# A four-layer scan tower and a mixture of experts on one core: tower work reordered, identity products added in front of late waits

## What was changed

In the tower, GpSimd makes the scale of the rows between the two low halves of the convolution instead of after them. TensorE turns the rows before the last of the three u and v products instead of after it. Beta's products no longer stand in one block between output product and sums, but in three parts before, between and after z products; they write to `TP[0]` instead of `MM[3]`, and VectorE adds them after the scan. In the mixture, `warm` adds products of the identity with itself, whose result nobody reads, ahead of waits of TensorE.

```diff
--- before.py
+++ after.py
@@ -217,7 +217,7 @@
         def add_beta(dv, l):
 
             ub = pc[:, l, 0, UB:UB + 3]
-            return dv.tensor_tensor(ub, MM[3][:, 8:11], ub, ALU.add)
+            return dv.tensor_tensor(ub, TP[0][:, 0:3], ub, ALU.add)
 
         def low_w(dv, k, l):
 
@@ -315,6 +315,9 @@
                     pl.wait_ge(s["pe_c"], 2 * (i - 1))
                 hi, lo = uchi[:, p], uclo[:, p]
                 pl.tensor_tensor(lo, uc[:, p, 0, :], hi[:, 0, :].bitcast(F32), ALU.subtract).then_inc(s["dv_uclo"], 1)
+                if i:
+                    pool_rs(i + 2)
+                    pl.wait_ge(s["pl_nb"], i + 3)
                 pl.wait_ge(s["dv_uclo"], 2 * i + 1)
                 pl.tensor_tensor(hi[DB:P, 1, :], uc[0:DB, p, 1, :], hi[0:DB, 1, :].bitcast(F32), ALU.subtract).then_inc(s["dv_uclo"], 1)
                 pl.wait_ge(s["dv_uclo"], 2 * i + 2)
@@ -324,7 +327,6 @@
                 if i:
                     low_gate(i)
                     low_conv(i)
-                    pool_rs(i + 2)
                 else:
                     low_conv(i)
                     low_gate(i)
@@ -812,8 +814,6 @@
                     k = i - 2
                     kc = k % NC
                     dv.wait_ge(s["ac_y"], k + 1)
-                    if c == 2 and l + 1 < LAYERS:
-                        add_beta(dv, l + 1).then_inc(s["dv_phi"], 1)
                     dv.wait_ge(s["bou"], k + 1)
                     for t in range(TPC):
                         dv.wait_ge(s["pe_o"], 2 * k + t // 2 + 1)
@@ -852,6 +852,8 @@
                                                 scalar=pc[r, k // NC, h, BCM:BCM + 1], in1=hs[r, h, :, 1:],
                                                 op0=ALU.add, op1=ALU.mult).then_inc(s["dv_hc"], 1)
                 if c == 2 and l + 1 < LAYERS:
+                    dv.wait_ge(s["pe_ph"], 3 + l)
+                    add_beta(dv, l + 1).then_inc(s["dv_phi"], 1)
                     low_w(dv, "u", l + 1)
                 if c == 3 and l + 1 < LAYERS:
                     low_w(dv, "z", l + 1)
@@ -894,20 +896,22 @@
                     r = pe.transpose(TP[h][0:PH[h], t * P:(t + 1) * P], xn[:, j % 2, t, h * P:h * P + PH[h]], ident[:])
                 r.then_inc(s["pe_t"], 1)
 
-        def pe_beta(pe, l):
-            pe.wait_ge(s["dw_u"], 16 * (l + 1))
-            for n, c in enumerate((UA, UV, VA)):
-                for h in range(H2):
-                    r = pe.matmul(MM[3][:, 8 + n:9 + n], wst["u"][0:PH[h], h, c], pc[0:PH[h], l, h, B_:B_ + 1],
-                                  start=(h == 0), stop=(h == 1))
+        def pe_beta(pe, l, n):
+            for h in range(H2):
+                r = pe.matmul(TP[0][:, n:n + 1], wst["u"][0:PH[h], h, (UA, UV, VA)[n]], pc[0:PH[h], l, h, B_:B_ + 1],
+                              start=(h == 0), stop=(h == 1))
             return r
 
         @block.tensor
         def _(pe):
             pe.wait_ge(s["ld_c"], 16)
-            pe_beta(pe, 0).then_inc(s["pe_ph"], 1)
+            pe.wait_ge(s["dw_u"], 16)
+            for n in range(3):
+                r = pe_beta(pe, 0, n)
+            r.then_inc(s["pe_ph"], 1)
             pe.wait_ge(s["ident_ok"], 2)
             pe.wait_ge(s["pads"], 3)
+            pe.wait_ge(s["lo_wu"], 1)
             pe_tr(pe, 0)
             for i in range(STEPS + 2):
                 l, c, p = i // NC, i % NC, i % 2
@@ -921,11 +925,14 @@
                         pe.wait_ge(s["dv_inp"], 2 * (i - 1))
                     five(pe, MM[0][:], *wu, UA, *x).then_inc(s["pe_u"], 1)
                     five(pe, MM[1][:], *wu, UV, *x).then_inc(s["pe_u"], 1)
+                if c == 3 and l + 1 < LAYERS:
+                    pe.wait_ge(s["dv_phi"], 5 + l)
+                if i <= STEPS:
+                    pe_tr(pe, i + 1)
+                if i < STEPS:
                     if i >= 2:
                         pe.wait_ge(s["dv_hc"], 2 * (i - 2) + 1)
                     five(pe, MM[2][:], *wu, VA, *x).then_inc(s["pe_v"], 1)
-                if i <= STEPS:
-                    pe_tr(pe, i + 1)
                 if i == 0:
                     pe.wait_ge(s["dv_phi"], 2)
                     for h in range(H2):
@@ -954,8 +961,6 @@
                                  sghi[:, k % 3], sglo[:, k % 3], slice(t * P, (t + 1) * P), rows=True)
                         if t % 2:
                             r.then_inc(s["pe_o"], 1)
-                    if c == 2 and l + 1 < LAYERS:
-                        pe_beta(pe, l + 1)
                     sums((2, 3)).then_inc(s["pe_y"], 1)
                 if i == STEPS + 1:
                     pe_keys(pe, 1)
@@ -972,12 +977,19 @@
                     five(pe, MM[0][:], *z, BZ, *x).then_inc(s["pe_bz"], 1)
                     if k >= 1:
                         pe.wait_ge(s["ac_y"], k)
-                    if c == 2 and l + 1 < LAYERS:
-                        pe.wait_ge(s["dv_phi"], 5 + l)
+                    beta = c == 2 and l + 1 < LAYERS
+                    if beta:
+                        pe.wait_ge(s["dw_u"], 16 * (l + 2))
+                        pe.wait_ge(s["dv_hlo"], 2 * (i + 2))
+                        pe_beta(pe, l + 1, 0)
                     five(pe, MM[3][:], *z, ZA, *x).then_inc(s["pe_z"], 1)
+                    if beta:
+                        pe_beta(pe, l + 1, 1)
                     if i < STEPS:
                         pe.wait_ge(s["ac_sig"], 2 * i + 1)
                     five(pe, MM[1][:], *z, BA, *x).then_inc(s["pe_b"], 1)
+                    if beta:
+                        pe_beta(pe, l + 1, 2).then_inc(s["pe_ph"], 1)
                     if i < STEPS:
                         pe.wait_ge(s["ac_sig"], 2 * i + 2)
                     five(pe, MM[2][:], *z, CA, *x).then_inc(s["pe_c"], 1)
@@ -1661,6 +1673,10 @@
                                           start=True, stop=True)
                         r.then_inc(s["f_yt"], 1)
 
+                def warm(bank, n):
+                    for _ in range(n):
+                        pe.matmul(bank[:, 0:P], ident[:], ident[:], start=True, stop=True)
+
                 def queries(e):
                     pe.wait_ge(s[f"ld_ws{e % 2}"], 16 * (e // 2 + 1))
                     if e == 0:
@@ -1678,6 +1694,8 @@
                 for e in range(E1N):
                     if e + 1 < E1N:
                         queries(e + 1)
+                    else:
+                        warm(OP[0], 10)
                     pe.wait_ge(s["g_n"], E2N * (e + 1))
                     for h in range(H2):
                         if e:
@@ -1686,6 +1704,7 @@
                             r = pe.transpose(TP[h][0:DH, q * P:(q + 1) * P], se2n[:, e % 2, q, h * DH:(h + 1) * DH], ident[:])
                         r.then_inc(s["g_tr"], 1)
 
+                warm(OP[0], 4)
                 pe.wait_ge(s["g_ev"], E1N)
                 pe.wait_ge(s["g_s"], E1N)
 
@@ -1708,10 +1727,13 @@
                     r.then_inc(s["h_tr"], 1)
 
                 match(0)
+                warm(TP[0], 5)
                 match_turn(0)
                 for q in range(NQ):
                     if q + 1 < NQ:
                         match(q + 1)
+                    else:
+                        warm(TP[0], 9)
                     pe.wait_ge(s["h_cn"], q + 1)
                     if q:
                         pe.wait_ge(s["h_wt"], q)
@@ -1728,6 +1750,8 @@
                     r.then_inc(s["h_dtr"], 1)
                     if q + 1 < NQ:
                         match_turn(q + 1)
+                    else:
+                        warm(TP[0], 3)
                     pe.wait_ge(s["h_d2"], q + 1)
                     if q:
                         pe.wait_ge(s["h_sle"], 2 * q)
@@ -1770,11 +1794,13 @@
                         r = pe.matmul(OP[n % 2][:, 0:D], ac2[:, n % 2, c, :], w2b[n][:, c, :], start=(c == 0), stop=(c == 3))
                     r.then_inc(s["x_down"], 1)
 
+                warm(TP[0], 6)
                 pe.wait_ge(s["h_sle"], 2 * NQ)
                 pe.wait_ge(s["h_wt"], NQ)
                 up(0, 0, -1)
                 experts(pe, expert)
 
+                warm(MM[2], 14)
                 for n in range(2):
                     pe.wait_ge(s[f"st_o{n}"], 8 * (KE - 2))
                     pe.wait_ge(s[f"ld_ws{n}"], 8 * E1N + 16)
```

## The computation

```python
def _block(x, g, bt, Wi, bi, cw, cb, wd, bd_, wB, bB_, wC, bC_, wo, bo):
    h = _layernorm(x, g, bt)
    uv = h @ Wi.T + bi
    u, v = (uv[..., :D], uv[..., D:])
    uc = _dwconv_causal(u, cw, cb)
    delta = jax.nn.softplus(uc @ wd.T + bd_)
    Bm = uc @ wB.T + bB_
    Cm = uc @ wC.T + bC_
    y = _selective_scan(uc, delta, Bm, Cm)   # h = h * exp(-delta) + uc * Bm;  y = sum(h * Cm)
    y = y * jax.nn.sigmoid(v)
    return x + (y @ wo.T + bo)
...
h = _L0_tok_ref(x, ...)                       # embedding, positions, four blocks
h = h + _L0_attn_ref(_layernorm(h, axis=-1), ...)
h = h + _L0_ffn_ref(_layernorm(h, axis=-1), ...)
```

## The kernel as it stood

| | us |
|---|---|
| median of 3 runs | 751.99 (748.63 to 754.51) |
| the profiled execution's own time | 749.91 |
| its span in the profile | 748.2 |
| PE busy | 641.3 (86%) |
| DVE busy | 451.8 (60%) |
| ACT busy | 373.3 (50%) |
| POOL busy | 278.0 (37%) |

### Its profile

One profiled execution on the slowest core, in us unless ns is written; L12 is line 12 of the kernel. 1 busy time (PEld: TensorE's weight loads), 2 busy tenths in 40 slices (PEclk: granted clock), 3 DMA queues, 4 the chain that ended last, 5 costly groups with the idle time before them and its releaser, 6 DMA issues.

```text
span 748.2 us, 11308 instructions
## 1 busy us (share of the span) xinstructions
PE 641.3 (86%) x3966; PEld 550.2 (74%) x3966; DVE 451.8 (60%) x1067; ACT 373.3 (50%) x944; POOL 278.0 (37%) x286
## 2 busy tenths in 40 slices
PE   1469989999999899698776788787999799999996
PEld 1358878877788787587765777554777599999995
DVE  6697868799669597745775565344566233333333
ACT  1765755665655555635565778444556222222220
POOL 6886455646545556625574321122000011111110
PEclk9977969999789699979998899999899799999999
DMA  6600010001000000000000200042400179999972
GB/s 120 164 0 1 1 59 11 1 2 59 11 1 2 5 1 1 0 1 1 1 0 1 64 0 1 7 133 91 193 1 2 55 246 310 323 302 326 324 241 101
DMA packets 24064, 59.19 MB, mean 79 GB/s; under 512 B 5496, under 2 KB 13040, under 8 KB 24008
## 3 DMA queue, kind: packets, MB, share of 16 engines
q1 hardware_dynamic: 19616, 53.70, 22.3%
q0 software_dynamic: 4128, 4.57, 3.0%
q10 hardware_dynamic: 264, 0.20, 0.1%
HBM read 53.70 MB, written 1.57 MB: 74 GB/s over the span
## 4 chain that ended last, share of the span: by engine, by line
PE 58%; DVE 13%; POOL 11%; ACT 9%; issue 7%; DMA 2%; SPq 0%; POOLq 0%; DVEq 0%; ACTq 0%
PE mm L184 13%; PE mm L1752 8%; PE op L1770 6%; PE op L184 5%; PE mm L1758 5%; PE mm L942 4%; DVE uc L797 2%; PE op L1738 2%; ACT xn L393 2%; PE op L1740 2%; PE tp L894 2%; DVE sl2T L1587 1%; POOL nb L268 1%; POOL rs L266 1%; PE mm L1720 1%
## 5 line engine op out<-in xcount | busy, mean ns | idle before, releaser
L1608 DVE SCALAR_TENSOR_TENSOR ac<-mm,b1b,gl 128x128 f32<-128x128 f32 x128 | 36.0, 344 | 92.3 <-ACT gl L1475 92.3
L797 DVE SCALAR_TENSOR_TENSOR uc<-u,pc,uc 128x512 f32<-128x512 f32 (+1 forms) x96 | 75.5, 800 | 26.5 <-ACT uc L528 24.1
L1378 POOL DMA_DIRECT2D oall<-osb x30 | 20.8, 693 | 187.4 <-DVE osb L1600 187.4
L1475 ACT ACTIVATE gl<-mm,b1b 128x128 f32<-128x128 f32 x128 | 36.5, 368 | 97.7 <-PE mm L1758 97.7
L184 PE MATMUL mm<-uchi,whi_z 128*128 128x512 f32 (+1 forms) x160 | 72.4, 452 | 3.1 <-ACT dec L567 3.1
L393 ACT ACTIVATE xn<-X,nb,rs 128x192 f32<-128x192 f32 x80 | 37.3, 538 | 69.8 <-POOL nb L268 69.8
L184 PE MATMUL mm<-uchi,wlo_z 128*128 128x512 f32 (+1 forms) x160 | 69.5, 435 | 0.0
L1752 PE MATMUL mm<-sl2T,w1b 128*128 128x128 f32 x512 | 63.9, 279 | 1.5 <-DVE sl2T L1587 1.5
L1752 PEld LDWEIGHTS mm<-sl2T,w1b 128*128 128x128 f32 x512 | 62.6, 195 | 2.0 <-DVE sl2T L1587 1.9
L306 POOL TENSOR_TENSOR sglo<-sig,sghi 128x512 fp32r<-128x512 f32 x16 | 22.3, 1394 | 102.6 <-ACT sghi L543 102.6
L1770 PE MATMUL op<-w2b,ac 128*128 128x192 f32 x256 | 50.2, 339 | 0.2 <-DVE ac L1608 0.2
(11 more groups left out here) (277 smaller groups left out, 1705.9 us busy)
## 6 DMA issues: line engine op xcount, KB each, us to landing
w1b<-w SPq DMA_DIRECT2D x32, 768.0 KB, 8.6
w2b<-w SPq DMA_DIRECT2D x32, 384.0 KB, 4.7
wsl<-wsl SPq DMA_DIRECT2D x8, 576.0 KB
b2b<-b SPq DMA_DIRECT2D x32, 96.0 KB, 7.0
oall<-osb POOLq DMA_DIRECT2D x30, 96.0 KB, 7.2
wst_z<-wz SPq DMA_DIRECT2D x4, 576.0 KB, 5.6
wst_u<-wu SPq DMA_DIRECT2D x4, 384.0 KB, 3.5
out<-X SPq DMA_DIRECT2D x8, 192.0 KB, 1.9
```

The lines of the kernel that those rows point to most:

```text
L797: dv.scalar_tensor_tensor(out=o, in0=u[r, p, h, :, k:k + S], scalar=pc[r, l, h, W1 + k - 1:W1 + k], in1=o, op0=ALU.mult, op1=ALU.add).then ...
L1475: ac.activation(gl[:, n % 2, c, :], MM[2 * (n % 2) + 1][:, c * P:(c + 1) * P], ACT.Gelu_apprx_tanh, bias=b1b[:, k, HID // P + c:HID // P + ...
L1608: dv.scalar_tensor_tensor(out=ac2[:, n % 2, c, :], in0=MM[2 * (n % 2)][:, c * P:(c + 1) * P], scalar=b1b[:, k, c:c + 1], in1=gl[:, n % 2, ...
```

## Measured

New time over old: 0.9421, so faster.

The changed kernel took 706.94 us (median of 4 runs, 704.12 to 712.98), before 750.96 us: a ratio of 0.9421 (95% interval 0.9347 to 0.9495).

What follows compares the result with a forecast made beforehand. The prediction took TensorE to bound the kernel, through waits and lower clock. Tower 6 + 6 + 3 = 15 us and mixture 6 us made 21 us off 752, so 731 us, range 712 to 747 us.

Steps and rivals of the forecast that it cites:

- That TensorE bounds the kernel in the tower: Tower: TensorE is busy in most of each step and loses twice, as waits and as work at the lower clock.
- The mechanism of the late rows: Tower: GpSimd makes the rows' scale last; moved ahead, it begins 1.3 us earlier, with up to 2 us more saved.
- The size taken from it: Tower: the earlier scale gains 6 of 14.5 us of open waits, and the shorter waits' clock 3 us more.
- Beta between products: Tower: beta put between products in three steps avoids half clock, counted as 2 us each.
- The row turns: Tower: turned between u products, rows are needed about 1.2 us earlier, which eats part of the gain in late steps.
- The mixture: Mixture: identity products in existing waits bring full clock where it was 0.51 and 0.50; 6 us in all.
- The way to slower: Tower: small operations still meet the scan, the second low half stretches it, turns delay the gate; 764 us, chance 0.05.

## Looking back

### Why the prediction was wrong

**The main cause of the measured outcome is the shorter way of GpSimd from the gate to the scale of the rows, which is one half of a ring that sets the pace of the tower's steps.** ScalarE cannot make the rows before GpSimd has their scale, makes the next step's gate only behind the rows, and GpSimd cannot begin the next low halves before that gate. With the scale made between the two low halves, the way from the gate's first low half to the finished scale is 7.52 us instead of 9.21; ScalarE's part takes 8.0 us wherever it doesn't wait for TensorE; and a step takes 16.19 us instead of 18.38. The kernel before with this change alone took 723.3 us instead of 751.0, and its tower was 25.3 us shorter, of 30.4 us with the whole change. The changed kernel with this part alone undone took 741.3 us against 706.9, and its tower was as long as before the change.

**That TensorE bounds the kernel in the tower** was the first step and is wrong as it was meant. TensorE was busy 210.9 of 220 us between 60 and 280 us before, but at a mean clock of 0.88. With the scale in its old place and TensorE's waits filled with identity products its clock was 1.00 and a step still took 18.08 us: in ten of thirteen steps the ring closed without a wait for TensorE. Where TensorE ran slowly the rows had time to come, so few waits showed.

**The mechanism of the late rows** was right in its first part: the scale stood behind a low half of 1.3 us, and that low half is what the change takes out of the way. The second part, up to 2 us more where the scale gets through before the scan, mostly did not come. The first operation of the scale no longer meets the scan (before, in the step read, it took 2.10 us and ended at 185.79 us, when the scan had ended at 185.75; after, 0.23 us), but the last one does in twelve of sixteen steps and takes 1.71 to 2.15 us there instead of 0.20. In all the way became 1.7 us shorter.

**The size taken from it** is the step that failed. The forecast had named 1.3 us and more for each step, but did not multiply by the steps; it took the waits of TensorE that could be seen (14.5 us without the one at the start) for all that was open, counted 6 us of them, and 3 us of clock behind shorter waits. For this term of 9 us the scale alone gave 2.06 us per step and 25.3 us in the tower, 27.7 us by the medians of the whole kernel. The visible waits were no bound, because TensorE is not a part of the ring: what a late scale costs it shows as a wait in one step and as half clock in the next, and what the clock gives back is waited away. With the scale in its old place and everything else changed, its waits for rows in those 220 us grew from 6.7 to 22.3 us while the clock rose from 0.88 to 0.94, and the tower was not shorter.

**Beta between products**, three times 2 us, had the right place and about the right size, but not by itself. With beta put back alone the lower clock stood behind all three blocks again (6.4 us of clock), the tower became 5.9 us longer and the kernel took 718.2 us. With the row turns put back alone the tower became 5.4 us longer, with both in their old places 5.1. So the two give some 5 us together, and only together; these are single executions, and two whose towers were alike differed by 1.7 us.

**The row turns**, taken as a small loss because they need the rows earlier, were a gain: put back alone, 717.0 us. They did wait 7.1 us in the steady part where there was no wait with the turns behind, so the cost that the forecast named is there; it is outweighed by the clock, which was 0.57 in two stretches of 12 us with them put back and 1.00 without.

**The mixture**, 6 us, was read from the right rows: without the identity products its first match and its last round before the experts stood at 0.57 and 0.54 again. The kernel without them took 718.4 us, so 11.5 us more by the medians, while the profiled executions of the two differ by 2.0 us only. The stages show 2 to 3 us between the first slots and the experts, 1 to 5 us from there to the end, and nothing at the first match, where the clock rose over 20 us; where the rest of the 11.5 us lies stays open.

The Trainium skill, "TensorE: Matmul & The Clock Gate", section "What's actually happening", says that the gate goes by how busy TensorE has been recently. The trace agrees where waits were filled: identity products whose result nobody reads raised the clock of the steady part from 0.94 to 1.00. The profile's busy share is not enough to foresee it: with the scale alone changed TensorE was busy without a pause from 64 to 76 us, with a block of one-column products in it, and the clock fell to 0.57 in the last four. The filled waits show as well that the clock alone is not time: the kernel became 3 us faster by it.

**The way to slower** did not come about as a whole, though a part of it did. In three of sixteen steps the second low half, now behind the scale, ran into the start of the scan, and the scan took 3.06 to 3.09 us instead of 2.30. But before the change nine of sixteen scans took more than 2.30 us, up to 3.85, behind other work of GpSimd, so the scans as a whole became shorter (median 2.42 before, 2.30 after). The turns in front of the last u product did wait, 7.1 us in 220, but with them put back the tower was 5.4 us longer.

### What to carry to other kernels

When engines hand work round in a ring, find which engines are in it, add up the ring, and size a change by what it takes off the ring, times the steps. The waits of the busiest engine are no upper bound, above all where that engine is outside the ring and half clock hides the rest. A busy TensorE at half clock is to be counted as partly idle before it is called the bound. Filling its waits tells the two apart: if the clock rises to full and the pace stays, the ring is elsewhere. Here the last operation of the scale still waits out the scan in most steps, so by the same working there is more to take off; no run tried it.

### What the runs showed of the hardware

A tiny operation of GpSimd on 128 x 4 elements takes 0.20 or 0.23 us alone and up to 2.22 us when it starts behind VectorE's scan; in 20 of 20 such places of two traces it ended within 0.04 us of the scan's end. It holds the other way round too: where an operation of GpSimd on 64 x 512 elements was under way when the scan started (it still had 0.90 to 0.92 us to go), the scan took 3.06 to 3.09 us instead of 2.30. So the order of small operations against one long operation of another engine can be worth more than their own time.

A product of the 128 x 128 identity with itself in fp32 makes two entries in the trace, and ten of them took 2.39 us at full clock.
